# In the tile stage of a graph and expert layer, each gather waits for the landing of the one before

## The chip, the cores and the metric

The kernel runs on one core of a Trainium2 chip. The metric is the device time of one execution in microseconds, over several executions; lower is better.

## The reference

`x` has 12500 rows (nodes) of 256 numbers, and there are 212500 edges with a source node, a destination node and a weight. The layer adds a graph term and then a mixture-of-experts term to `x`:

```python
# 1: graph
h   = layernorm(x) @ W                                   # 12500 x 256
agg = segment_sum(h[dst] * edge_weight[:, None], src)    # one sum per node
x   = x + agg + bias
# 2: experts, E = 8, of which the top 2 count, hidden width 512
xn     = layernorm(layernorm(x)) * gamma + beta
logits = xn @ Wr + br
w      = softmax over the two largest logits, 0 elsewhere
y      = sum over e of  w[e] * (gelu(xn @ W1[e] + b1[e]) @ W2[e] + b2[e])
out    = x + y
```

## The kernel before

**Ahead of the tile stage** the kernel computes all rows of `h` and stores them in HBM as `h_table`, each row as two float16 halves (high and low part, 1024 bytes together). It also sorts the edges by their summing node into a list in HBM. The list is cut into *units* of 128 x 8 places: 128 partitions, and in each of them a run of 8 edges (`RUN = 8`). A place has the row number to gather, the place of its node in the tile, and the weight. 232 units are listed; the last of them are padding.

**The tile stage** goes over 98 tiles of 128 nodes. Five engines work on it, each with its own program, tied by semaphores:

- SyncE loads the list of each unit into `listed` (a ring of 8) ahead of time. In `serve` it waits until TensorE has used up the unit that lies in the buffer that unit `u` is to have (`s_summed`), and then raises `s_room` (line 487).
- GpSimd (POOL) does the gathers (`gather`, lines 556 to 567). A unit takes 8 of them; each is one indirect DMA that brings 128 rows of `h_table`, one to a partition, into a slice of `stage`. `stage` has 4 buffers (`RU = 4`) with one landing semaphore each (`s_gat`). Each gather adds 16 to it when it has landed. Before a unit POOL waits for its list (`s_list`) and for room (`s_room`). Halfway through unit `u`, ahead of its fifth gather, it waits until all eight gathers of unit `u - 1` have landed, and then raises `s_gath`, by which TensorE knows that unit `u - 1` is there. After the last unit it waits and raises `s_gath` once more.
- VectorE makes the matrices that select and weigh the edges of a unit (`target_rows`, lines 1038 to 1059, ring of 8), sums up and normalises each tile (`epilogue`), and adds the experts' results.
- TensorE sums a tile in `chunks` (lines 1324 to 1341): for each unit that has edges of the tile it waits for `s_gath` and for VectorE's matrix and does 16 matmuls (lines 1335 and 1337). A unit that reaches over the border of two tiles is used by both. Between the chunks of two tiles lies an eighth of the expert work of four tiles: `hidden` (line 1367) and `expert` (line 1380).
- ACT does the gelu (lines 689 and 691), loads the rows of `x` and stores the results.

All waits in these loops are on semaphore values that are computed from the loop's counter; the helper `reached` (line 387) does them, so that their line in the profile is 391, 393 or 395. `s_gate` is a semaphore that only counts; nothing waits for it.

Of the kernel before, what the change touches and what calls it, by code (L numbers as in the profile page):

```python
# [5 lines left out]
def gnn_moe_layer_kernel(  # L6
# [64 lines left out]
    RUN = 8  # L71
# [15 lines left out]
    RU = 4  # L87
    RL = 8
# [12 lines left out]
    with ctx:  # L101
# [5 lines left out]
        def sem(name):  # L107
            return ctx.enter_context(nc.semaphore(name))
# [247 lines left out]
        s_gat = [sem(f"s_gat{k}") for k in range(RU)]  # L356
# [30 lines left out]
        def reached(eng, s, value, gate=True):  # L387

            if isinstance(value, int):
                if value > 0:  # L390
                    eng.wait_ge(s, value)
                return
            eng.wait_ge(s, value)
            if gate:
                eng.sem_inc(s_gate, 1)
# [103 lines left out]
        @block.gpsimd  # L499
        def _(pool):  # L500
            nc.gpsimd.memset(ident[:, :], 0.0).then_inc(s_const, 1)
            nc.gpsimd.memset(before_f[:, :], 1.0).then_inc(s_const, 1)
            nc.gpsimd.iota(iota_i[:, :], pattern=[[1, ROWS]], base=0, channel_multiplier=0).then_inc(s_const, 1)
            nc.gpsimd.iota(part_i[:, :, :], pattern=[[0, BATCH], [1, RQ]], base=0,
                           channel_multiplier=RQ).then_inc(s_const, 1)
            pool.wait_ge(s_const, 4)
            nc.gpsimd.affine_select(out=ident[:, :], in_=ident[:, :], compare_op=ALU.not_equal, fill=1.0,
                                    base=0, pattern=[[-1, P]], channel_multiplier=1).then_inc(s_const, 1)
            nc.gpsimd.affine_select(out=before_f[:, :], in_=before_f[:, :], compare_op=ALU.is_gt, fill=0.0,
                                    base=0, pattern=[[1, P]], channel_multiplier=-1).then_inc(s_const, 1)  # L510

            pool.wait_ge(s_cast, 2)
            nc.gpsimd.tensor_tensor(field[:, 3, :], wgt[:, :], field[:, 2, :], ALU.subtract).then_inc(s_wfield, 1)

            def low_rows(t):
                pool.wait_ge(s_hrow, t + 1)
                nc.gpsimd.tensor_tensor(hrow_hl[:, t % 2, D:2 * D], hrow[:, t % 2, :], hrow_hl[:, t % 2, 0:D],
                                        ALU.subtract).then_inc(s_hhl, 1)

            def low_weights(n):  # L520
                e, second = n // 2, n % 2
                hi = (w2h if second else w1h)[:, e, :, :].rearrange("p k n -> p (k n)")
                lo = (w2l if second else w1l)[:, e, :, :].rearrange("p k n -> p (k n)")
                pool.wait_ge(s_whi, n + 1)
                nc.gpsimd.tensor_tensor(lo, wstage[:, n % 2, :], hi, ALU.subtract).then_inc(s_wlo, 1)

            def scatter(B):
                pool.wait_ge(s_posted, B + 1)
                pool.wait_ge(s_wrec, B + 1)
                for j in range(BATCH):  # L530
                    for r in range(RQ):
                        pool.indirect_dma_start(  # L532
                            out=list_v,
                            out_offset=bass.IndirectOffsetOnAxis(ap=didx[B % 4][:, j, r:r + 1], axis=0),
                            in_=record[:, B % 4, j, r, :], in_offset=None).then_inc(s_scat[B % 4], 16)

            for b in range(NT):
                if b in step1 and step1[b] >= 1:
                    low_rows(step1[b] - 1)
            for i in range(NT // 2):  # L540
                low_rows(step2[i] - 1)
                if 1 <= i <= 2 * NE:
                    low_weights(i - 1)
            for g in range(NGRP):
                if g in step3:
                    low_rows(step3[g] - 1)
                if g % BATCH == 1 and g > BATCH:
                    scatter(g // BATCH - 1)
            scatter(NB - 1)

            pool.wait_ge(s_tables, 1)
            blocks = pool.value_load(blocks_i[0:1, 0:1], min_val=1, max_val=NU // RL)
            for k in range(2):
                pool.wait_ge(s_hst[k], 16 * (NT // 2))

            def gather(b, k):
                u = b * RL + k
                reached(pool, s_list, 16 * (u + 1))
                reached(pool, s_room, u + 1)
                for c in range(RUN):  # L560
                    if c == RUN // 2 and not (isinstance(u, int) and u == 0):
                        reached(pool, s_gat[(k - 1) % RU], 16 * RUN * (b * (RL // RU) + (k - 1) // RU + 1))
                        pool.sem_inc(s_gath, 1)
                    pool.indirect_dma_start(  # L564
                        out=stage[:, (k % RU) * UNIT + 2 * D * c:(k % RU) * UNIT + 2 * D * (c + 1)], out_offset=None, in_=h_table[:, :],
                        in_offset=bass.IndirectOffsetOnAxis(ap=listed[:, k, c:c + 1].bitcast(i32), axis=0),
                    ).then_inc(s_gat[k % RU], 16)

            for k in range(RL):
                gather(0, k)  # L570
            with pool.Fori(1, blocks) as b:
                for k in range(RL):
                    gather(b, k)
            reached(pool, s_gat[(RL - 1) % RU], 16 * RUN * (RL // RU) * blocks)
            pool.sem_inc(s_gath, 1)
# [893 lines left out]
```

## Time and profile before

| | |
|---|---|
| time, median of 3 runs | 6008.59 us (5990.65 to 6018.02) |
| the profiled execution: time | 6028.45 us |
| its span | 6026.7 us |
| its mean granted TensorE clock | 0.821 |
| busy share of the span | PE 69%, DVE 45%, POOL 40%, ACT 23% |

The profile is of one execution. PE is TensorE's matmuls and PEld its weight loads, DVE is VectorE, POOL GpSimd and SP SyncE; a q behind the name is the engine's sequencer, which waits and issues. A gather stands in the profile as a POOL instruction DMA_INDIRECT of line 564. "area" is one large buffer that holds `stage` and most other tiles.

### The profile page before, as it was taken

The numbers are of one execution on the slowest core, as the hardware profiler recorded it, in microseconds if no ns is written. First come the engines' busy times: TensorE is split into PE (matmuls) and PEld (weight loads), VectorE is DVE, ScalarE is ACT, GpSimd is POOL, SyncE is SP. The second block draws the span as 40 slices with busy tenths as digits, with TensorE's granted clock in tenths as the row PEclk, the third lists the DMA queues.
The fourth block names the chain that finished last, engine by engine and source line by source line (L and its number), as shares of the span: only waits on it lengthen the run. The fifth ranks groups of instructions, "written<-read, shape, count | busy, mean of one in ns | idle before, by whom it ended". The sixth has DMA issues, their size and how long they took to land. (4 is left out here: it accounts for less than half of the span.)

```text
span 6026.7 us, 85347 instructions
## 1 busy us (share of the span) xinstructions
PE 4158.4 (69%) x24317; PEld 2496.4 (41%) x24318; DVE 2741.7 (45%) x6536; ACT 1410.8 (23%) x2674; POOL 2386.7 (40%) x2237
## 2 busy tenths in 40 slices
PE   6764422777777777767777777777777677777779
PEld 4443421444444444434444444444444344444445
DVE  7995742444443434434444444344444344444443
ACT  2521000222222222222222222222222222222223
POOL 1337886433333333333333333333333333333331
PEclk9986655988888888888888888888888788888889
DMA  4311002222111111111111111121111221121121
GB/s 143 108 49 34 11 9 56 65 57 59 53 54 49 55 54 53 56 56 53 56 56 55 53 52 53 52 56 55 52 55 53 56 56 53 56 56 55 54 56 22
DMA packets 213534, 329.57 MB, mean 55 GB/s; under 512 B 80339, under 2 KB 151320, under 8 KB 213144
## 3 DMA queue, kind: packets, MB, share of 16 engines
q0 software_dynamic: 97280, 246.55, 14.9%
q1 hardware_dynamic: 82484, 44.21, 2.7%
q10 hardware_dynamic: 33380, 34.00, 1.9%
q8 instruction: 197, 3.23, 0.2%
q14 instruction: 193, 1.58, 0.1%
HBM read 295.83 MB, written 28.75 MB: 54 GB/s over the span
## 5 line engine op out<-in xcount | busy, mean ns | idle before, releaser
L564 POOL DMA_INDIRECT area<-h_table,listed x1856 | 1844.0, 994 | 3115.3 <-SPq L487 2564.1
L1367 PE MATMUL bank<-area,w1h 128*128 128x512 f16 x3200 | 1091.4, 422 | 634.0 <-ACT area L691 338.3
L1380 PE MATMUL bank<-w2h,area 128*128 128x256 f16 x6400 | 1291.9, 287 | 300.9 <-issue 277.9
L689 ACT ACTIVATE area<-bank,b_t 128x512 f32<-128x512 f32 x800 | 550.9, 689 | 3042.7 <-remote 2003.5
L1157 DVE TENSOR_TENSOR area<-area 128x512 f16<-128x512 f32 x800 | 552.6, 692 | 1162.8 <-ACT area L691 994.6
L1380 PE MATMUL bank<-w2l,area 128*128 128x256 f16 x3200 | 918.0, 287 | 134.0 <-issue 133.7
L1335 PE MATMUL bank<-area 128*128 x2608 | 901.7, 390 | 92.5 <-issue 73.3
L1380 PEld LDWEIGHTS bank<-w2h,area 128*128 128x128 f16 x6400 | 650.2, 102 | 553.9 <-issue 380.8
L1367 PE MATMUL bank<-area,w1l 128*128 128x512 f16 x1600 | 673.1, 421 | 92.4 <-issue 91.3
L1367 PEld LDWEIGHTS bank<-area,w1h 128*128 128x128 f16 x3200 | 316.5, 104 | 1004.9 <-issue 456.7
L1337 PE MATMUL bank<-area 128*128 x2608 | 724.6, 278 | 3.7 <-issue 3.3
L1172 DVE SCALAR_TENSOR_TENSOR area<-bank,wfull,area 128x256 f32<-128x256 f32 x800 | 383.3, 479 | 365.7 <-remote 292.8
L691 ACT ACTIVATE area<-bank,b_t 128x512 f16<-128x512 f32 x800 | 547.3, 684 | 0.0
L1055 DVE TENSOR_TENSOR area<-area,listed 128x1024 f16 x652 | 423.0, 689 | 107.7 <-DVE area L1047 65.2
L1380 PEld LDWEIGHTS bank<-w2l,area 128*128 128x128 f16 x3200 | 326.4, 102 | 307.8 <-issue 201.2
L532 POOL DMA_INDIRECT edge_list<-area,didx x256 | 416.5, 1627 | 77.2 <-issue 77.2
L1335 PEld LDWEIGHTS bank<-area 128*128 x2608 | 259.4, 99 | 452.8 <-issue 233.8
L1107 DVE TENSOR_TENSOR area<-xt,bank 128x256 f32<-128x256 f32 x98 | 41.0, 419 | 752.3 <-remote 699.7
L1367 PEld LDWEIGHTS bank<-area,w1l 128*128 128x128 f16 x1600 | 168.0, 105 | 328.9 <-issue 178.4
L1337 PEld LDWEIGHTS bank<-area 128*128 x2608 | 259.2, 99 | 65.9 <-issue 16.2
L1312 PE MATMUL bank<-area 128*128 128x128 f16 x1664 | 153.3, 269 | 187.2 <-DVE area L999 187.0
L1044 DVE TENSOR_SCALAR rel<-listed,tile_no 128x8 f16 x326 | 81.0, 248 | 381.6 <-issue 334.0
(211 smaller groups left out, 3279.0 us busy)
## 6 DMA issues: line engine op xcount, KB each, us to landing
area<-h_table,listed POOLq DMA_INDIRECT x1856
area<-in_x_dram SPq DMA_DIRECT2D x194, 128.0 KB, 2.1
h_table<-area SPq DMA_DIRECT2D x97, 128.0 KB
xt<-in_x_dram ACTq DMA_DIRECT2D x97, 128.0 KB
out_dram<-area ACTq DMA_DIRECT2D x24, 512.0 KB
area<-in_L_ffn_W_dram ACTq DMA_DIRECT2D x16, 512.0 KB, 3.9
edge_list<-area,didx POOLq DMA_INDIRECT x256
listed<-edge_list SPq DMA_DIRECT2D x232, 12.0 KB
```

Source lines behind the costliest of these rows:

```text
L532: pool.indirect_dma_start(out=list_v, out_offset=bass.IndirectOffsetOnAxis(ap=didx[B % 4][:, j, r:r + 1], axis=0), in_=record[:, B % 4, j, ...
L564: pool.indirect_dma_start(out=stage[:, (k % RU) * UNIT + 2 * D * c:(k % RU) * UNIT + 2 * D * (c + 1)], out_offset=None, in_=h_table[:, :], ...
L689: nc.scalar.activation(h32[:, m, :], psH[m % 2][:, :], ACT.Gelu, scale=1.0 / WSCALE, bias=b1_t[:, e * KH + m:e * KH + m + 1])
L691: nc.scalar.activation(hh[:, e % 2, m, :], psH[m % 2][:, :], ACT.Gelu, scale=1.0 / WSCALE, bias=b1_t[:, e * KH + m:e * KH + m + 1]).then_i ...
L1055: made = nc.vector.tensor_tensor(target[:, ds((i % TR) * TGT + part * (TGT // 2), TGT // 2)].rearrange("p (j s e) -> p j s e", j=RUN // 2, ...
L1157: nc.vector.tensor_tensor(hl[:, e % 2, m, :], h32[:, m, :], hh[:, e % 2, m, :], ALU.subtract).then_inc(s_hl, 1)
L1172: nc.vector.scalar_tensor_tensor(acc[:, fpar, q, :], psY[(SB + e * SB + q) % 3][:, 0:D], wfull[:, q, e:e + 1], acc[:, fpar, q, :], ALU.mul ...
L1312: nc.tensor.matmul(ps_out[B % 2][:, j * NF * Q:(j + 1) * NF * Q], ohs[:, h, c // 2, :, c % 2], rhs[:, h, c // 2, :, :, c % 2].rearrange("p ...
L1335: nc.tensor.matmul(psA[:, :], target[:, ds(at, P, 2)], stage[:, ds(rows, 2 * D)], start=False, stop=False)
L1337: last = nc.tensor.matmul(psA[:, 0:D], target[:, ds(at + TGT // 2, P, 2)], stage[:, ds(rows, D)], start=False, stop=False)
L1367: last = nc.tensor.matmul(psH[m % 2][:, :], a, c, start=(k == 0 and n == 0), stop=(k == KD - 1 and n == 2))
L1380: last = nc.tensor.matmul(psY[(SB + e * SB + q) % 3][:, 0:D], a, c[:, e, m, :], start=(m == 0 and n == 0), stop=(m == KH - 1 and n == 2))
```

## The change

In `gather`, the wait halfway through a unit goes. Each gather but the first of a unit now waits until the one before it in the unit has landed: the count of its buffer's semaphore after `c` gathers of this unit. The first gather of a unit waits until all eight of the unit before have landed, and the signal `s_gath` to TensorE is given there. So one gather is in flight at a time. What each gather brings, and where to, is as before.

```diff
                 reached(pool, s_list, 16 * (u + 1))
                 reached(pool, s_room, u + 1)
                 for c in range(RUN):
-                    if c == RUN // 2 and not (isinstance(u, int) and u == 0):
+                    if c > 0:
+                        reached(pool, s_gat[k % RU], 16 * (RUN * (b * (RL // RU) + k // RU) + c))
+                    elif not (isinstance(u, int) and u == 0):
                         reached(pool, s_gat[(k - 1) % RU], 16 * RUN * (b * (RL // RU) + (k - 1) // RU + 1))
                         pool.sem_inc(s_gath, 1)
                     pool.indirect_dma_start(
```

## Rows read from the trace of the kernel before

**Rows 1.** The page: its head, and the gathers among the costliest groups.

```profile
span 6026.7 us, 85347 instructions
...
L564 POOL DMA_INDIRECT area<-h_table,listed x1856 | 1844.0, 994 | 3115.3 <-SPq L487 2564.1
```

**Rows 2.** Waits: engine line waited for, total us, times, longest us.

```profile
SPq L395 <- PE bank L1337: 4346.1, 204, 56.0
...
PE bank L1335 <- POOLq L563: 12.7, 3, 12.1
```

**Rows 3.** Busy time by engine over the tile stage.

```profile
958.00:5912.00 4954.00, 3571.49 (x20108) 2063.61 (x20108) 2035.89 (x5019) 1167.65 (x2031) 1843.34 (x1856) 0.83 0.20 55
```

**Rows 4.** Instructions of lines 1044 (one per chunk iteration) and 1340 (one per tile).

```profile
L1044 DVE TENSOR_SCALAR rel<-listed,tile_no x326: 219/226/387, 959.0 to 5853.9; 128x8 f16 x163
...
L1340 PE MATMUL bank<-zero_h x98: 158/172/173, 986.7 to 5894.9; 1*128 1x1 f16 x98
```

**Rows 5.** Short windows: PE, PEld, DVE, ACT, POOL busy, clock, DMA share, GB/s.

```profile
2930.00:2935.00 5.00, 4.51 (x26) 2.24 (x23) 4.29 (x9) 0.00 (x0) 4.09 (x4) 1.00 0.41 107
...
2940.00:2960.00 20.00, 5.72 (x13) 1.43 (x14) 0.00 (x0) 0.00 (x0) 13.37 (x15) 0.55 0.35 99
...
2965.00:2970.00 5.00, 5.00 (x35) 3.60 (x34) 3.38 (x8) 2.65 (x5) 0.00 (x0) 0.90 0.01 3
```

**Rows 6.** POOL's timeline: start, duration, instruction, idle time before it and releaser.

```profile
958.30 0.98 POOL L564 DMA_INDIRECT area<-h_table,listed  x1 [4.92 <-SPq L487]
...
2927.12 0.95 POOL L564 DMA_INDIRECT area<-h_table,listed  x1 [27.20 <-SPq L487]
...
2936.57 0.95 POOL L564 DMA_INDIRECT area<-h_table,listed  x1 [0.31 <-issue]
...
2946.63 0.95 POOL L564 DMA_INDIRECT area<-h_table,listed  x1 [0.30 <-issue]
...
2994.48 0.95 POOL L564 DMA_INDIRECT area<-h_table,listed  x1 [0.30 <-issue]
```

**Rows 7.** Windows of 1 us after the first gather, columns as in rows 5.

```profile
959.00:960.00 1.00, 0.58 (x1) 0.10 (x1) 0.96 (x3) 0.00 (x0) 0.70 (x2) 0.50 0.04 12
960.00:961.00 1.00, 0.00 (x0) 0.00 (x0) 0.72 (x2) 0.00 (x0) 0.83 (x1) 0.50 0.50 131
```

**Rows 8.** POOL's sequencer past the wait for a unit's landing; ns, first and last start.

```profile
L395 POOLq EVENT_SEMAPHORE  x1: 17/17/17, 2939.5 to 2939.5; - x1
L395 POOLq EVENT_SEMAPHORE  x1: 17/17/17, 2949.4 to 2949.4; - x1
L395 POOLq EVENT_SEMAPHORE  x1: 17/17/17, 2997.3 to 2997.3; - x1
L395 POOLq EVENT_SEMAPHORE  x1: 17/17/17, 3041.3 to 3041.3; - x1
```

**Rows 9.** POOL's timeline around one landing.

```profile
3029.01 0.95 POOL L564 DMA_INDIRECT area<-h_table,listed  x1 [23.24 <-SPq L487]
...
3038.46 0.95 POOL L564 DMA_INDIRECT area<-h_table,listed  x1 [0.30 <-issue]
...
3040.97 0.95 POOL L564 DMA_INDIRECT area<-h_table,listed  x1 [0.30 <-issue]
3042.23 0.95 POOL L564 DMA_INDIRECT area<-h_table,listed  x1 [0.30 <-issue]
```

**Rows 10.** SyncE's signals of room, and POOL's sequencer past the second of them.

```profile
L487 SPq EVENT_SEMAPHORE  x1: 17/17/17, 2926.3 to 2926.3; - x1
L487 SPq EVENT_SEMAPHORE  x1: 17/17/17, 3028.2 to 3028.2; - x1
...
L395 POOLq EVENT_SEMAPHORE  x1: 17/17/17, 3028.3 to 3028.3; - x1
```

**Rows 11.** TensorE's timeline at the start of the last chunk iteration.

```profile
5892.22 0.39 PE L1335 MATMUL bank<-area 128*128 x1 [0.26 <-issue]
```

## The prediction

> **What bounds the kernel now.** I read the page first, for the stage that the change touches. GpSimd (POOL) issues 1856 gathers, is busy 1844 us on them, and sits idle 3115 us before them, 2564 us of it until a semaphore that SyncE's line 487 sets [rows 1]. That is the "room" semaphore. The waits of SyncE say who holds it back: TensorE's chunk matmuls, 4346 us [rows 2]. So today the gathers are not the pace-setter on average; they run in bursts as fast as POOL issues them, then stand still until TensorE has freed a buffer.
>
> The windows by stage come next. The tile stage runs from the first gather at 958.3 [rows 6] to about 5912 us; TensorE is busy 3571 of its 4954 us, POOL 1843 [rows 3]. With 98 tiles [rows 4] that is 36.4 us of TensorE work a tile against 50.5 us of time a tile. Where the other 14 us lie is seen in short windows through one burst: from 2940 to 2960 TensorE is busy 5.72 us of 20, ACT and VectorE nothing, while POOL gathers; from 2965, with the gathers over, TensorE is back at 5.00 of 5 [rows 5]. The page's releaser there is "issue", a wait for nothing that the profile shows. So bursts of gathers slow the other engines, and a change that thins the bursts could give time back. The reader should keep that in mind: it is the main argument against my forecast.
>
> How many gathers matter? The chunk loop ran 326 times over 98 tiles [rows 4]; neighbouring tiles share a unit at each of the 97 borders, so 229 of the 232 units hold work: 229 x 8 = 1832 gathers. The last three units are padding, and nobody waits for them before the end.
>
> **The change, part by part.**
>
> *Removed:* the wait and the signal halfway through a unit. *Added:* ahead of gathers 1 to 7 of every unit, a wait for the landing of the gather before; ahead of gather 0, a wait for the whole unit before, followed by the signal to TensorE (s_gath). All in all 1855 waits in place of 231 (and one at the end, kept).
>
> *What one such wait costs.* Back to back, gathers start 1.26 us apart: 0.95 busy and 0.30 idle [rows 9]. In the new order gather n+1 cannot start before three things have passed: the issue of n, its flight, and the handing over from the semaphore to the next start.
>
> First, start to release. A gather's 0.95 us on POOL is only the issue: of the first gather, started at 958.30 [rows 6], the data move between 960 and 961 [rows 7]. Today's single wait per unit already shows the whole of it. The sequencer runs ahead of the engine and stands at the wait while queued gathers run, so the moment it gets past is the landing: the units' last gathers started at 2936.57, 2946.63, 2994.48 and 3038.46 [rows 6, 9], and the sequencer passed at 2939.5, 2949.4, 2997.3 and 3041.3 [rows 8]: 2.93, 2.77, 2.82 and 2.84 us, mean 2.84. It lies so close in all four that it is the landing and not a late arrival of the sequencer.
>
> Second, release to next start. The case to read is a POOL that stands idle for room: SyncE's signal fell at 2926.3 and 3028.2 [rows 10], and the gathers began at 2927.12 [rows 6] and 3029.01 [rows 9], 0.82 and 0.81 us later; the second start is 0.71 behind POOL's own passing at 3028.3 [rows 10]. The times are rounded to 0.1; I take the middle, 0.77. At a unit's first gather the signal to TensorE stands in between; 3041.3 to 3042.23 is 0.93 [rows 8, 9], but there POOL was busy until 3041.92, so this is an upper end.
>
> Third, the sum: 2.84 + 0.77 = **3.61 us** a gather against 1.26 now. Bounds: 2.77 + 0.71 = 3.48 and 2.93 + 0.93 = 3.86.
>
> The Trainium skill has a rule that would give less. "DMA: Bandwidth & Descriptors", section on the anatomy of one DMA on the GpSimd path, puts a DMA at about 2.0 us fixed plus bytes over 436 GB/s; for these 128 KB that is an estimated 2.3 us end to end. The rows say 2.84 to the release alone, and the measurement decides; what the rule's time would do is a rival below.
>
> *Against that, the slack.* The gathers are hidden as long as one takes no more than the stage allows: from 958.3 to the last chunk iteration, which starts at 5892.22 [rows 11], there are 4934 us for 1832 gathers, the last of which must land (2.9 us): (4934 - 2.9) / 1831 = 2.69 us. 3.61 is over it, so POOL becomes the bound, and its wait for room goes to nearly nothing. A unit takes 8 x 3.61 = 28.9 us; a tile needs 229 / 98 = 2.34 units, 67.5 us. TensorE's 36.4 us of work a tile fit into that even beside its waits for gathers: four buffers hold more than a tile's gathers, and POOL goes on filling them while TensorE is in the expert matmuls.
>
> *Moved:* the signal that a unit has landed goes from the middle of the next unit to its beginning, four gathers (5.0 us now) earlier. Today TensorE shows 12.7 us of waiting for it in three places [rows 2], so as a gain I cost it at nothing; afterwards, TensorE waits on it at every unit, but a constant shift doesn't change the rate. Queued behind the new wait on POOL are the next gathers and this signal, nothing else; SyncE's list loads and ACT's loads and stores are on other queues.
>
> *What thinner bursts give back* goes into TensorE's idle time and is worth nothing once POOL is the bound. It counts only if POOL isn't.
>
> *The end:* from the start of the last chunk iteration to the end of the span there are 6026.7 - 5892.2 = 134.5 us [rows 1, 11], which I carry over: the expert matmuls of the last tiles.
>
> **The sum:** 958.3 + 1831 x 3.61 (6609.9) + 2.9 + 134.5 = 7705.6; with 1.75 between span and time of the profiled execution, 7707. That execution (6028.45) lies 20 us above the median of the timed runs (6008.59), so I say **7700 us**, 28% slower.
>
> **The rivals.**
>
> *A. The gather is quicker than I read, and the kernel gets faster.* Should the next gather's issue overlap the semaphore's way, so that only the flight of the data counts, the point that decides is 2.69 us a gather. Data end by 2.7 us after the start at the latest [rows 7]; with 2.5 us POOL would need 958.3 + 1831 x 2.5 + 139 = 5675 us, and since TensorE would lose its slow stretches (36.4 us a tile against 8 x 2.34 x 2.5 = 46.8) the kernel would follow: 6% faster. For it: the slow stretches are real. Against: the four releases at 2.77 and over are already past the point, before any handing over. 4%. By the page's 2.3 us the same sum gives 5308 us.
>
> *B. The handing over costs nothing*, because the next gather stands in the engine's queue and starts on release: 2.84 us a gather, 958.3 + 1831 x 2.84 + 139 = 6297, 5% slower. Against: the two idle starts of [rows 6, 9, 10]. 8%.
>
> *C. The slow stretches spread.* Gathers are now in the air for 2.84 of every 3.61 us without end. If TensorE's slow rate (5.72 / 20 = 0.29 [rows 5]) holds whenever one is in the air, its rate is 0.79 x 0.29 + 0.21 = 0.44, a tile takes 36.4 / 0.44 = 83 us, more than POOL's 67.5, and the time is 958.3 + 98 x 83 + about 100 = 9190. If each gather costs a fixed piece instead (0.71 of 1.26, 0.9 us), the loss is 0.9 / 3.61 = 25%, a tile takes 49 us, and POOL's pace hides it. For the second: from 2930 to 2935 TensorE is busy 4.51 us of 5 with gathers in full flow [rows 5]. 13%, with anything from 7700 to 9190.
>
> *D. The change does nothing*, since each gather has landed before the next would be issued. At a start every 1.26 us and 2.84 to the release two are always in the air, so the new wait must bind. 1%.
>
> **How the numbers follow.** My forecast gets 74%, A 4%, B 8%, C 13%, D 1%. The forecast's own range by the bounds: 958.3 + 1831 x 3.48 + 139 = 7469 to 958.3 + 1831 x 3.86 + 139 = 8165. Leaving out A, B, D and the upper half of C (19 to 20%) gives 7400 to 8450. About 0.5% is what a measurement of this kernel can tell from no change; only A is faster by more (4%), D is the same (1%), the rest slower (95%).
>
> **What would show it.** Right: gathers about 3.6 us apart from the first to the last, POOL's wait for SyncE's line 487 gone, TensorE waiting for POOL's signal at line 1331's place, the tile stage 1.34 times as long. TensorE's slow stretches should be shorter inside, though worth nothing. Wrong: starts under 2.9 us apart (B, or A under 2.69); POOL still waiting long for room while TensorE crawls at a busy share of a third (C); unchanged bursts (D).

## The result, and the profile after

The changed kernel takes **7785.05 us** (median of 8 runs, 7778.0 to 7789.19) against 6010.78 us for the kernel before (8 runs): a ratio of **1.2952, 95% interval 1.2934 to 1.2969**. One further run, not among the eight, took 7807.86 us. The forecast was 7700 us. The profiled execution took 7782.49 us, with a span of 7780.5.

The page, its head and two of its costliest groups (line, engine, operation, busy us and mean ns of one, then idle time before it and what ended most of it):

```profile
span 7780.5 us, 87307 instructions
...
L566 POOL DMA_INDIRECT area<-h_table,listed x1856 | 1836.2, 989 | 4968.5 <-DMA area<-h_table,listed 4829.3
L1337 PE MATMUL bank<-area 128*128 x2608 | 1176.1, 479 | 3224.7 <-POOLq L565 3191.6
```

The gathers have moved from line 564 to 566. POOL's idle time ahead of them was ended by SyncE's signal of room [rows 1]; now a landing ends it. The waits of the whole kernel (total us, times, longest), with SyncE's queue below them:

```profile
POOL area L566 <- DMA area<-h_table,listed: 4829.3, 1823, 4.7
...
PE bank L1337 <- POOLq L565: 3191.6, 154, 28.6
...
POOL area L566 <- SPq L487: 18.3, 6, 4.8
```

```profile
SPq L395 <- PE bank L1339: 6319.4, 228, 66.4
```

POOL's wait for room fell from 2564.1 us [rows 1] to 18.3. TensorE, which waited 12.7 us for gathers [rows 2], now waits 3191.6. SyncE's 6319.4 us is the same wait as in [rows 2], and costs nothing now: it stands there with buffers handed out ahead. The lesson in reading is that the largest wait in the list isn't always the one that sets the pace. Follow each waiter to what it waits for: SyncE stands for TensorE, TensorE for POOL's signal, and POOL for the landing of its own last gather, where the chain ends.

The gathers themselves, grouped by line (duration, first and last start; idle time by releaser; issue to landing):

```profile
L566 POOL DMA_INDIRECT area<-h_table,listed x1856: 952/952/1478, 961.6 to 7760.1; - x186
...
  DMA area<-h_table,listed: 4829.3, 1823
  issue: 108.3, 23
...
DMA to landing us min/median/max: 2.6/2.8/5.1
```

POOL's timeline, a stretch in the middle and the 1832nd gather, which is the last that is needed:

```profile
3012.92 0.95 POOL L566 DMA_INDIRECT area<-h_table,listed  x1 [2.61 <-DMA area<-h_table,listed]
3016.40 0.95 POOL L566 DMA_INDIRECT area<-h_table,listed  x1 [2.53 <-DMA area<-h_table,listed]
3020.10 0.95 POOL L566 DMA_INDIRECT area<-h_table,listed  x1 [2.74 <-DMA area<-h_table,listed]
...
7650.92 0.95 POOL L566 DMA_INDIRECT area<-h_table,listed  x1 [2.92 <-DMA area<-h_table,listed]
```

and TensorE's first matmul of the last chunk iteration:

```profile
7654.59 0.60 PE L1337 MATMUL bank<-area 128*128 x1 [26.12 <-POOLq L565]
```

The starts are 3.48 and 3.70 us apart, where they were 1.26 [rows 9]. From 961.6 to 7650.92 there are 1831 steps of 3.653 us on average. TensorE starts 3.67 us after the last needed gather, straight on POOL's signal.

Windows (columns as in [rows 5]): the stage, a stretch in which TensorE works, one in which it waits, and the end:

```profile
961.00:7672.00 6711.00, 3425.55 (x20122) 2091.79 (x20123) 2023.47 (x5025) 1179.10 (x2040) 1816.27 (x1836) 0.75 0.15 41
...
3025.00:3040.00 15.00, 0.00 (x0) 0.00 (x0) 6.42 (x13) 0.00 (x0) 4.08 (x4) 0.56 0.14 39
3055.00:3070.00 15.00, 14.71 (x97) 9.88 (x98) 6.59 (x17) 6.45 (x12) 3.92 (x4) 1.00 0.16 45
7655.00:7685.00 30.00, 30.00 (x202) 20.30 (x201) 14.39 (x41) 14.49 (x24) 6.54 (x7) 0.94 0.17 32
```

TensorE is now either at full (14.71 of 15 and 30.00 of 30 us, with gathers in flight all the while) or at nothing for want of a unit. The slow stretch of [rows 5], 5.72 of 20, is not found here. Over the stage TensorE's granted clock is 0.75, against 0.83 in [rows 3]; in the window of waiting it is 0.56, close to the lower of its two levels (1.2 and 2.4 GHz).

### The profile page after: what moved, and what is told of

Its sections match the earlier page's. It is cut to its first block and busy times, and to the rows that moved or that the text cites. A ratio compares the mean times of both kernels' runs of the same rounds, so it can differ in the third digit from the quotient of the medians.

```text
span 7780.5 us, 87307 instructions
## 1 busy us (share of the span) xinstructions
PE 4007.2 (52%) x24317; PEld 2518.9 (32%) x24318; DVE 2731.8 (35%) x6536; ACT 1418.1 (18%) x2674; POOL 2379.5 (31%) x2237
## 3 DMA queue, kind: packets, MB, share of 16 engines
q14 instruction: 193, 1.58, 0.1%
## 5 line engine op out<-in xcount | busy, mean ns | idle before, releaser
L566 POOL DMA_INDIRECT area<-h_table,listed x1856 | 1836.2, 989 | 4968.5 <-DMA area<-h_table,listed 4829.3
L1337 PE MATMUL bank<-area 128*128 x2608 | 1176.1, 479 | 3224.7 <-POOLq L565 3191.6
L1337 PEld LDWEIGHTS bank<-area 128*128 x2608 | 305.3, 117 | 3730.1 <-issue 3587.3
L1382 PE MATMUL bank<-w2h,area 128*128 128x256 f16 x6400 | 1166.7, 273 | 0.8 <-DVE area L1159 0.8
L1369 PE MATMUL bank<-area,w1h 128*128 128x512 f16 x3200 | 955.7, 380 | 3.3
L1382 PE MATMUL bank<-w2l,area 128*128 128x256 f16 x3200 | 872.2, 273 | 0.0
L1339 PE MATMUL bank<-area 128*128 x2608 | 856.5, 328 | 0.0
L1382 PEld LDWEIGHTS bank<-w2h,area 128*128 128x128 f16 x6400 | 626.2, 98 | 149.7 <-DVE area L1159 1.1
L1369 PE MATMUL bank<-area,w1l 128*128 128x512 f16 x1600 | 606.4, 379 | 0.0
L1339 PEld LDWEIGHTS bank<-area 128*128 x2608 | 304.3, 117 | 84.6
L1049 DVE TENSOR_TENSOR area<-pair_no,rel 128x1024 f16<-128x1024 f16 x326 | 226.4, 695 | 11.2
```

Source lines behind the costliest of these rows:

```text
L566: pool.indirect_dma_start(out=stage[:, (k % RU) * UNIT + 2 * D * c:(k % RU) * UNIT + 2 * D * (c + 1)], out_offset=None, in_=h_table[:, :], ...
L1049: nc.vector.tensor_tensor(equal[:, :, :, :], pair_no[:, :, :].unsqueeze(1).to_broadcast([P, RUN // 2, P, 2]), rel[:, :].rearrange("p (j e) ...
L1337: nc.tensor.matmul(psA[:, :], target[:, ds(at, P, 2)], stage[:, ds(rows, 2 * D)], start=False, stop=False)
L1339: last = nc.tensor.matmul(psA[:, 0:D], target[:, ds(at + TGT // 2, P, 2)], stage[:, ds(rows, D)], start=False, stop=False)
L1369: last = nc.tensor.matmul(psH[m % 2][:, :], a, c, start=(k == 0 and n == 0), stop=(k == KD - 1 and n == 2))
L1382: last = nc.tensor.matmul(psY[(SB + e * SB + q) % 3][:, 0:D], a, c[:, e, m, :], start=(m == 0 and n == 0), stop=(m == KH - 1 and n == 2))
```

## The experiments

The result left two questions. Is it the round trip of each gather, on POOL, that sets the time, with the break-even at 2.69 us? And what were TensorE's slow stretches in the kernel before, which the change swept away, and which the prediction, under rival C, leaned to taking as a small fixed loss for each gather? Kernels 2, 9 and 10 are variants of the changed kernel, all others of the kernel before. Each ratio is to the kernel before on the same chip.

**1. The old wait and signal, moved alone.** One part of the change: the single wait per unit goes from the fifth gather to the first.

```diff
-                    if c == RUN // 2 and not (isinstance(u, int) and u == 0):
+                    if c == 0 and not (isinstance(u, int) and u == 0):
```

> The kernel before, with only its one wait per unit and the signal to TensorE moved from the fifth gather to the first; no waits between the gathers of a unit. Theory (the loss is one round trip of 3.6 us per gather, and it shows only where the sum over the gathers passes 2.69 us each): one wait per unit adds 3.61 - 1.26 = 2.35 us to a unit, 1.55 us a gather, far below 2.69, so 5950 to 6060 us. Rival (the early wait at a unit's head is itself what costs, since POOL then stands still between units): over 6150 us.

Measured: **4903.17 us, ratio 0.814 (0.8123 to 0.8158)**. Both theories failed: the kernel became 19% faster. What follows is that moving the wait together with the signal, of which only the signal was costed, and at nothing, is worth over 1100 us. The changed kernel has this move too; the waits inside a unit, which are all that it has besides, hide it.

**2. Gathers in pairs.** The changed kernel with waits ahead of gathers 0, 2, 4 and 6 only.

```diff
-                    if c > 0:
+                    if c > 0 and c % 2 == 0:
...
-                    elif not (isinstance(u, int) and u == 0):
+                    elif c == 0 and not (isinstance(u, int) and u == 0):
```

> The changed kernel with the waits ahead of the second, fourth, sixth and eighth gather left out: two gathers go together, then POOL waits for both. Theory: a pair takes 1.26 + 3.61 = 4.87 us, 2.44 a gather, under 2.69; POOL alone would then end at 958 + 1831 x 2.44 + 109 = 5535 us, and if TensorE's slow stretches need more than two gathers in the air the time is 5500 to 5700. Rival (any overlap of gathers brings the slow stretches back): about 6000 or over.

Measured: **5736.83 us, ratio 0.9507 (0.948 to 0.9533)**. POOL is still the bound: it waits for landings, and TensorE for POOL (`POOLq L565`, 1145.2 us). Gathers start 2.542 us apart up to the 1832nd: 958.7 + 1831 x 2.542 = 5613, and 130 us behind that make the span of 5743. The step was expected at 2.44, and the time is some 37 us above the expected range. A spacing just under the break-even of 2.69 does make the kernel faster, and the rival's 6000 us is not seen.

**3. Two in flight.** Two landing semaphores used in turn; each gather waits for the one two before it, and the signal to TensorE follows at `c == 1`. The lines that set `FLY = 2` and make the semaphores are left out here, and so are the waits after the last unit.

```diff
-                    if c == RUN // 2 and not (isinstance(u, int) and u == 0):
-                        reached(pool, s_gat[(k - 1) % RU], 16 * RUN * (b * (RL // RU) + (k - 1) // RU + 1))
+                    reached(pool, s_fly[c % FLY], 16 * ((RL * RUN // FLY) * b + (k * RUN + c) // FLY))
+                    if c == FLY - 1 and not (isinstance(u, int) and u == 0):
                         pool.sem_inc(s_gath, 1)
...
-                    ).then_inc(s_gat[k % RU], 16)
+                    ).then_inc(s_fly[c % FLY], 16)
```

> Each gather waits for the one before the one before it (two semaphores in turn), so two are in flight at any time. Theory: 3.61 / 2 = 1.81 us a gather, far below 2.69, so POOL does not set the time. If the slow stretches are gone as they are with one in flight, TensorE's own work does: 958 + 98 x 36 to 42 + 100 = 4590 to 5170 us. Rival A (the slow stretches come with any overlap): 5800 to 6200. Rival B (each gather costs the other engines a fixed piece whatever the pace): 5900 to 6100.

Measured: **4605.25 us, ratio 0.7633 (0.7611 to 0.7654)**. Its page:

```profile
PE 3774.3 (82%) x24317; PEld 2450.6 (53%) x24318; DVE 2713.5 (59%) x6536; ACT 1421.6 (31%) x2674; POOL 2454.1 (53%) x2237
...
L565 POOL DMA_INDIRECT area<-h_table,listed x1856 | 1916.4, 1033 | 1662.9 <-DMA area<-h_table,listed 982.3
```

Gathers start 1.92 us apart, TensorE is busy 82% of the span in place of 69%, and no slow stretch is left, though one gather is nearly always in flight. The theory's range holds, and both rivals fall.

**4. Four in flight.** The same code with `FLY = 4`.

> The same with four semaphores: at most four in flight. Theory: POOL's own issue of 1.26 us a gather is longer than 3.61 / 4 = 0.90, so the waits never bind and the pace is that of the kernel before: 5950 to 6060 us, with its slow stretches. Rival (what counts is that POOL's sequencer cannot run ahead and fill queues, not the pace): clearly under 5900.

Measured: **6134.39 us, ratio 1.0188 (1.0161 to 1.0215)**. The limit of four hardly binds at a start every 1.26 us and a landing after 2.8; POOL again waits for room (2292.4 us) and the slow stretches are back. The time is some 75 us above the expected range and 1.9% above the kernel before; why it isn't the same is not shown. Where two help, four don't.

**5. The pause without the early signal.** The kernel before, with its wait and signal left at `c == 4`, and one more wait for the unit before at `c == 0`.

```diff
-                    if c == RUN // 2 and not (isinstance(u, int) and u == 0):
+                    if c in (0, RUN // 2) and not (isinstance(u, int) and u == 0):
                         reached(pool, s_gat[(k - 1) % RU], 16 * RUN * (b * (RL // RU) + (k - 1) // RU + 1))
-                        pool.sem_inc(s_gath, 1)
+                        if c > 0:
+                            pool.sem_inc(s_gath, 1)
```

> The kernel before, signal and wait at the fifth gather kept, and a second wait for the landing of the unit before added at the first gather: the pause of about 2.4 us per unit without the early signal. Theory M (the slow stretches come when POOL issues gathers back to back for longer than about one unit, 10 us, and a pause ends them): 4850 to 5150 us, near the kernel that has both. Theory S (the earlier signal to TensorE is what helped): 5950 to 6060 us.

Measured: **4901.68 us, ratio 0.8142 (0.8113 to 0.817)**, the same as experiment 1. TensorE learns of each unit as late as before, so the earlier signal is worth nothing here, as predicted; the pause at the head of the unit is worth the whole gain. POOL's timeline across one pause, and two windows with gathers in them:

```profile
3014.16 0.95 POOL L565 DMA_INDIRECT area<-h_table,listed  x1 [0.30 <-issue]
3015.41 0.95 POOL L565 DMA_INDIRECT area<-h_table,listed  x1 [0.30 <-issue]
3019.00 0.95 POOL L565 DMA_INDIRECT area<-h_table,listed  x1 [2.64 <-DMA area<-h_table,listed]
3020.25 0.95 POOL L565 DMA_INDIRECT area<-h_table,listed  x1 [0.30 <-issue]
```

```profile
3010.00:3020.00 10.00, 9.68 (x69) 6.53 (x68) 5.93 (x19) 4.81 (x8) 5.79 (x7) 1.00 0.28 81
3020.00:3030.00 10.00, 9.40 (x63) 5.77 (x60) 3.53 (x7) 4.15 (x9) 6.66 (x7) 1.00 0.38 106
```

One step of 3.59 us in eight, the others 1.26 as before, and TensorE is busy 9.68 and 9.40 of 10.

**6. The wait at the second gather** (`if c == 1` in place of `c == RUN // 2`). The wait is still for the unit before, whose last gather started two starts earlier, so the step that it makes is shorter.

> Wait and signal at the second gather of a unit instead of the fifth: POOL pauses by 3.61 - 2 x 1.26 = 1.1 us a unit instead of 2.35, and the signal is one gather later than at the first. Theory M: a shorter pause helps less, 4900 to 5500 us. Theory S: the signal is nearly as early, so near 4900 us, and not over 5000.

Measured: **5404.38 us, ratio 0.8965 (0.8914 to 0.9017)**. The step is 2.37 us (2.38 between the rounded starts shown), and about half of the gain is there, as theory M allows; theory S falls.

```profile
2997.82 0.96 POOL L564 DMA_INDIRECT area<-h_table,listed  x1 [0.30 <-issue]
3000.20 0.95 POOL L564 DMA_INDIRECT area<-h_table,listed  x1 [1.42 <-DMA area<-h_table,listed]
```

**7. The pause in every second unit** (`c == (RUN // 2 if k % 2 else 0)`): runs of 16 gathers.

> Wait and signal at the first gather in every second unit (a pause of 2.35 us after 16 gathers), at the fifth gather in the others. Theory M: runs are 16 gathers, 20 us, and their second half is slow: 5300 to 5750 us. Theory S: half of the gain of 1125 us, 5400 to 5500 us. If a pause every 20 us is enough: under 5050 us.

Measured: **5484.01 us, ratio 0.9116 (0.909 to 0.914)**. Half of the pauses, about half of the gain. The time lies in the ranges of both theories and so doesn't decide between them; experiment 5 has done that.

**8. Half rows**, in the kernel before: each gather brings only the high halves, 512 bytes a row.

```diff
-                        out=stage[:, (k % RU) * UNIT + 2 * D * c:(k % RU) * UNIT + 2 * D * (c + 1)], out_offset=None, in_=h_table[:, :],
+                        out=stage[:, (k % RU) * UNIT + 2 * D * c:(k % RU) * UNIT + 2 * D * c + D], out_offset=None, in_=h_table[:, :],
```

The lines that clear the buffers once ahead of the first gather are left out here.

> The kernel before with each gather bringing the first 512 of the 1024 bytes of each row (the low parts of h are left out of the sums; the buffers are cleared once at the start, some 15 us). If it is the bytes moved that slow the other engines, the slow stretches shrink by about half: 5300 to 5600 us. If it is the issue of back-to-back gathers, whatever they move: 5950 to 6060 us.

Measured: **6027.28 us, ratio 1.0008 (0.9987 to 1.0029)**. The queue with the gathers moved about half the bytes, and the time didn't move. The queue (packets, MB, share) in the kernel before and here:

```profile
q0 software_dynamic: 97280, 246.55, 14.9%
q0 software_dynamic: 67584, 124.92, 8.0%
```

A window in one of its bursts:

```profile
3046.00:3056.00 10.00, 2.91 (x8) 0.60 (x8) 4.83 (x17) 1.27 (x2) 7.56 (x9) 0.63 0.18 52
```

TensorE is busy 2.91 of 10 us with 52 GB/s in transfer, as slow as with 99 GB/s [rows 5]. The bytes are not the cause.

**9. Half rows, one in flight.** The changed kernel with the edit of experiment 8.

> The changed kernel with half rows (512 of 1024 bytes of each row; the low parts of h are left out of the sums; buffers cleared once, some 15 us). Theory (a round trip is nearly all fixed: issue, way to and from the memory, handing over): the data's share is what e8_half_rows shows, 2.16 instead of 2.44 us from start to last packet, so 3.39 us a gather and 971 + 1831 x 3.39 + 106 = 7285 us; 7150 to 7400. Rival (the bytes set the pace): half the 2.4 us that the change added per gather goes, about 2.5 us a gather, under 5900 us.

Measured: **7344.37 us, ratio 1.1951 (1.1927 to 1.1976)**. To the 1832nd gather the starts are 3.408 us apart: half the bytes take 0.245 us off 3.653, so most of the round trip doesn't depend on them. The Trainium skill ("DMA: Bandwidth & Descriptors", the anatomy of one DMA on the GpSimd path) has the same form, a large fixed part and a small one by bytes; its 436 GB/s would make these 64 KB an estimated 0.15 us, and the runs show 0.245.

**10. Runs of four.** The changed kernel with waits ahead of gathers 0 and 4 only (`if c == RUN // 2` in place of `if c > 0`, and `elif c == 0 and not` in place of `elif not`).

> The changed kernel with waits at the first and the fifth gather alone: runs of four. Theory: 4 x 1.26 + 2.35 = 7.4 us for four, 1.85 a gather, and no slow stretches, since runs are short: 958 + 1831 x 1.85 to 1.95 + 105 = 4450 to 4635 us, near the kernel with two in flight (4605). Rival (what helps there is that never more than two are in flight): 4900 or over, as with runs of eight.

Measured: **4662.32 us, ratio 0.7594 (0.758 to 0.7607)**, on a chip on which the kernel before took 6137.76 us; some 27 us above the range that was expected, and far from the rival's. Inside a run the gathers are 1.26 us apart, with several in flight; TensorE has no slow stretches, as a window of 40 us shows. So several in flight are harmless if the run is short. With experiment 3 this is the best version found.

```profile
3000.00:3040.00 40.00, 39.34 (x257) 25.09 (x258) 26.91 (x62) 13.93 (x24) 21.27 (x22) 1.00 0.26 72
```

**11. A busy pause of 1 us.** The kernel before, with a memset on POOL at the head of each unit, into a tile that nothing reads; the lines that make the tile and its semaphore are left out here.

```diff
+                reached(pool, s_fill, u)
+                nc.gpsimd.memset(filler[:, :], 0.0).then_inc(s_fill, 1)
```

> The kernel before, with a memset of 128 x 1024 float32 on POOL ahead of every unit (some 1.8 us; a row of its own in the profile) and no other wait on a landing than before: POOL stops issuing for 1.8 to 2.1 us every eight gathers, but its sequencer runs ahead as before. Theory M1 (a stop of the issue is what ends the slow stretches): between the pause of 1.1 us (5404) and that of 2.35 us (4902), 4950 to 5250 us. Theory M2 (the wait must let POOL's queue run empty): 5950 to 6100 us.

Measured: **6026.63 us, ratio 0.9818 (0.9784 to 0.9852)**. The memset was shorter than expected:

```profile
3032.57 0.95 POOL L568 DMA_INDIRECT area<-h_table,listed  x1 [0.30 <-issue]
3033.53 0.96 POOL L563 MEMSET filler<- 128x1024 f32 x1
3034.66 0.96 POOL L568 DMA_INDIRECT area<-h_table,listed  x1 [0.17 <-issue]
```

The step is only 2.09 us, so this run couldn't tell whether POOL has to stand waiting, or whether the pause was too short. The next one does.

**12. A busy pause of 3 us.** The same with a memset three times as long (`filler` of 3072 columns).

> The kernel before, with work for GpSimd alone at the head of every unit: a memset of 128 x 3072 f32 in a tile that nothing reads. The one of 1024 columns took 0.96 us, so this one should take about 2.9 us, with gathers some 4.0 us apart across it, longer than the pause in which each unit waited for the landing of the one before it at its head (3.6 us). The last gather of the unit before it lands 2.8 us after its start, that is some 1.9 us into the memset, so for about 1 us nothing is in flight, though GpSimd never stands still. Theory L (what relieves the other engines is that for a moment no gather is in flight, however GpSimd spends the time): the time is like that of the kernels with a wait at each head, 4850 to 5200 us, and the short windows lose their slow stretches. Theory S (GpSimd itself must stand waiting with nothing queued): the slow stretches stay, and the time lies near that of the kernel before, 5900 to 6150 us; the 229 x 2.9 = 660 us that the memsets take come out of GpSimd's 2564 us of waiting for room. A value between 5200 and 5900 would say that both count.

Measured: **4924.83 us, ratio 0.8014 (0.7988 to 0.8041)**.

```profile
3011.18 0.95 POOL L568 DMA_INDIRECT area<-h_table,listed  x1 [0.30 <-issue]
3012.13 2.68 POOL L563 MEMSET filler<- 128x3072 f32 x1
3014.97 1.46 POOL L568 DMA_INDIRECT area<-h_table,listed  x1 [0.17 <-issue]
```

```profile
3000.00:3010.00 10.00, 8.48 (x45) 4.95 (x45) 6.25 (x9) 4.96 (x9) 8.01 (x8) 0.83 0.26 75
3010.00:3020.00 10.00, 9.35 (x67) 6.34 (x66) 3.69 (x7) 6.14 (x12) 8.62 (x7) 1.00 0.24 68
```

POOL went straight from gathers into the memset and back, with a step of 3.79 us across it and 619.2 us of added work in all. It waited for no landing at the head of a unit, and the kernel is 20% faster. Theory S falls: neither the wait nor POOL's standing still is needed. Of theory L the pause holds, but not that nothing must be in flight, since in experiment 3 nearly always one is; what fits both is the time without a new gather.

**Where in a run the slowness begins.** With this the trace of the kernel before can be read anew. A run of gathers is taken to begin where a start lies more than 2.6 us after the one before, and runs of a single gather are left out; for each place in a run, this is the share of the time to the next start in which TensorE is busy, averaged over all runs of the kernel (98 in the kernel before, 15 to 24 gathers long but for one; 232 in experiment 5; 163 in experiment 7, of which 69 go past the eighth; 111 in experiment 6, of which 91 go past the ninth):

```
place in the run           1    2    3    4    5    6    7    8    9   10   11   12   13   14   15
before                  0.99 0.83 0.99 0.93 0.97 0.91 0.78 0.61 0.48 0.30 0.25 0.30 0.26 0.22 0.28
5, a pause each 8       0.90 0.89 0.98 0.96 0.96 0.89 0.80
7, a pause each 16      0.94 0.89 0.98 0.94 0.94 0.87 0.76 0.59 0.48 0.45 0.46 0.38 0.37 0.32 0.35
6, a step of 2.37 in 8  0.98 0.84 0.97 0.92 0.95 0.93 0.81 0.61 0.41 0.43 0.65 0.76 0.77 0.68 0.63
```

Up to the sixth gather of a run TensorE loses little. From the eighth it is slowed, and from the tenth it is down to a quarter, for as long as the run lasts. A pause ahead of the ninth comes just in time; a short one brings part of it back (experiment 6, places 11 to 15). The time from a gather's start to its last packet hardly changes: 2.48 us on average at the first place of a run, 2.51 at the tenth, 2.58 at the fifteenth. So the gathers don't get in each other's way. Something else changes while they are issued at 1.26 us, and doesn't at 1.92 (experiment 3).

The trace says more on what it is. Here are TensorE's instructions at the end of the burst of [rows 5], a window at places 10 to 13 of another run (columns as in [rows 5]), and a tile's last matmul with the VectorE instruction that waits for its signal:

```profile
2954.14 0.37 PE L1380 MATMUL bank<-w2l,area 128*128 128x256 f16 x1 [2.40 <-issue]
...
2954.84 0.10 PEld L1380 LDWEIGHTS bank<-w2h,area 128*128 128x128 f16 x1 [1.30 <-issue]
...
2955.54 0.37 PE L1380 MATMUL bank<-w2h,area 128*128 128x256 f16 x1 [1.03 <-issue]
2956.24 0.10 PEld L1380 LDWEIGHTS bank<-w2h,area 128*128 128x128 f16 x1 [1.30 <-issue]
```

```profile
3041.00:3045.00 4.00, 1.12 (x3) 0.31 (x3) 3.04 (x13) 0.00 (x0) 3.08 (x4) 0.51 0.35 98
```

```profile
2936.21 0.17 PE L1340 MATMUL bank<-zero_h 1*128 1x1 f16 x1
...
2961.15 0.42 DVE L1107 TENSOR_TENSOR area<-xt,bank 128x256 f32<-128x256 f32 x1 [25.77 <-remote]
```

First, the slowness is TensorE's alone: its instructions start one by one, 0.70 us apart or twice that, while VectorE, where it has work, is busy 3.04 of 4 us. Up to the 1832nd gather the kernel before has 878 such gaps of 0.70 or 1.40 us (within 0.02), together 779 us; experiment 8 has 880, experiment 5 has 78, experiment 10 has 2, experiment 3 has 1 and the changed kernel none. Second, TensorE's signals come late: VectorE's instruction starts 24.9 us after the matmul that it waits for ("remote" is the page's word where it finds no instruction just before the signal). The rise of that semaphore comes 6.3 us after the matmul's start in the median of the kernel before (91 rises found for 98 tiles) and 3.3 us in experiment 5, but 0.19 us in the changed kernel and in experiment 3. VectorE's and ACT's signals come 0.01 us after their instructions in all four. So ACT and VectorE, idle in the burst of [rows 5], were waiting for TensorE.

All kernels beside each other, by the mean step within a run (steps of 1.26 and the pause, over the run's length; for the changed kernel and experiments 2, 3, 9 and 10 the mean over the stage):

| kernel | mean step, us | ratio | what sets the pace |
|---|---|---|---|
| before, 8; 4 | 1.26 | 1; 1.0008; 1.0188 | TensorE, slowed |
| 11 | 1.36 | 0.9818 | TensorE, slowed |
| 6; 7 | 1.40; 1.41 | 0.8965; 0.9116 | TensorE, partly slowed |
| 1, 5; 12 | 1.55; 1.58 | 0.814, 0.8142; 0.8014 | TensorE |
| 3; 10 | 1.92; 1.95 | 0.7633; 0.7594 | TensorE and POOL, close |
| 2 | 2.54 | 0.9507 | POOL |
| 9; changed | 3.41; 3.65 | 1.1951; 1.2952 | POOL |

The change went from one side of this valley to the other.

## Why the prediction was right, step by step

*The round trip sets the time*: right. In the changed kernel and in experiments 2 and 9 the span is the start of the 1832nd gather plus some 129 us, at three spacings: 7650.9 + 129.6 = 7780.5, 5613.4 + 129.8 = 5743.2, and 7216.2 + 128.7 = 7344.9. The break-even of 2.69 lies between 2.54 (5% faster) and 3.41 (20% slower), as it should.

*The sum, term by term.* First gather: 961.6 for 958.3, +3.3. The step: 3.653 for 3.61, over 1831 steps +79. Landing to TensorE's start: 3.67 for 2.9, +0.8; the handing over was counted for each gather but left out for the last. The end: 7780.5 - 7654.6 = 125.9 for 134.5, -8.6. Together +75, which is 7780.6 for 7705.6.

*The mis-sized term is the step, and in it the issue.* The forecast took 0.95 us for each, and so 3.61 - 0.95 = 2.66 us of standing for the landing and the handing over. The trace has 4829.3 / 1823 = 2.65 us of idle time ended by a landing, so that part was met to 0.01. The mean issue, though, is 0.989 us: the median is 0.952, but some take up to 1.478. That is 0.04 x 1831 = 71 us. The mean of 994 ns stood in [rows 1]; the step was built from four gathers that were all of the common kind. Another 47 us are 23 gathers with 108.3 / 23 = 4.7 us ahead of them, 2.05 more than the rest; the 0.01 gives back some 20. These are means over all 1856 gathers, whose step is 3.665 (101 us over the forecast); up to the last one needed it is 3.653, and the padding behind it is slower.

*The end* was shorter since it held a slow stretch before and holds none now: TensorE is busy 30.00 of the 30 us from 7655, and the kernel before had 23.82 of 30 in the same place, from 5895 to 5925. That accounts for 6.2 of the 8.6 us.

*The moved signal is worth nothing*: right, by experiment 5 against 1. What was overlooked is that the wait moves with it and makes a pause between units.

*Thinner bursts give back nothing while POOL is the bound*: right for this change, but what slows whom was misread. The prediction has bursts slow "the other engines"; it is TensorE, and the others wait for its signals. Rival C priced the slow stretches at a fixed piece of each gather, 0.9 us, that goes on with one in flight, and the prediction took that form as the likelier. They don't cost that: with one in flight TensorE runs at full while gathers go. The 4.51 of 5 us in [rows 5], cited as a sign of a fixed piece, was only the start of a run, before the slowness set in. By the table above the slowness takes from the eighth place to the fifteenth 5.30 x 1.26 x 98 = 654 us (5.30 is the sum of the missing shares), and some 250 more in the 34 runs that go on to the 23rd: some 900 of the 1120 us that experiment 5 gained.

*The rivals.* A (a quick gather, faster): wrong, no step in the changed kernel is shorter than 2.97 us; what it says of a spacing of 2.5 is borne out by experiment 2. B (the handing over is free): wrong. C (the slow stretches spread): wrong in both its forms. D (no change): wrong.

*What stays open*: why a long run of gathers holds up TensorE's signals and then its instructions (the "issue" of its rows). Shown is that it isn't the bytes (8), isn't the landings getting late, isn't POOL being busy (12) and isn't the mere number in flight in a short run (10), that TensorE slows at about the eighth gather at 1.26 us a start, and that 3.6 us without a new one undo it after eight. After sixteen they don't undo it wholly: in experiment 7, in the 17 runs that begin less than 4 us after one of 14 or more, TensorE's share is down to 0.72 at the fifth place and 0.49 at the sixth, against 0.97 and 0.91 in the kernel before. Late code is hardly the cause: in the steps from the eighth place on, 1348 us in all, the trace of the kernel before has 27 packets of the two instruction queues, far fewer than gaps. That something of TensorE's, such as its signals, queues up at one pace and drains at another is a guess that would suit this; no run here tests it, and none tells whether the recording of the profile has a part in it.

## What to carry to other kernels

Waiting for each transfer ahead of the next puts its whole round trip on the issuing engine; divide the stage's time by the number of transfers for what one may take (2.69 us here), and read a step's mean from all instructions of its group, not from a few clean ones. But issuing without any stop has a price too, which here showed as idle time for "issue" and as late signals on TensorE, an engine that issues none of the transfers: look at it by the place in a run of transfers, and try a short pause or a limit of two in flight ahead of either extreme, which made this kernel 24% faster.

## What the hardware showed that was not expected

- Eight gathers in a row at 1.26 us cost TensorE little, and sixteen bring it down to a quarter of its pace. One step of 3.6 to 3.8 us in eight, spent waiting or in a memset, took the time down by 19 to 20%.
- In those bursts TensorE's signals reach the other engines late, by up to 25 us, and its instructions start 0.70 us apart; VectorE's and ACT's signals are not late.
- Halving the bytes of all gathers changed nothing where they run back to back (1.0008), and 0.245 us in 3.65 where they run one by one.
- In the changed kernel nearly every 96th gather starts about 5.9 us after the one before, with a landing like the others; 19 of the 23 gaps named above are these, and experiment 5 has a late start at the same 19 gathers. The row says "issue", and no run here tells why:

```profile
1342.74 0.95 POOL L566 DMA_INDIRECT area<-h_table,listed  x1 [2.71 <-DMA area<-h_table,listed]
1348.63 0.95 POOL L566 DMA_INDIRECT area<-h_table,listed  x1 [4.94 <-issue]
```

- A memset of 128 x 1024 f32 took POOL 0.96 us, and one of 128 x 3072 2.68 us.
